# A fused gated-linear-attention and mixture-of-experts kernel: opening and bridge reordered, an early plan from five sequences, narrow and wide last tiles alternating, down-projections two tiles behind

**Profile.** The page is one execution under the profiler, slowest core; times in us unless marked ns, Lnnn a source line. Parts: engine busy times, 40 slices in busy tenths (PEclk is TensorE's granted clock), DMA queues, the critical chain, the costliest instruction groups (busy, mean ns, idle before and its releaser), DMA issues.

```text
span 631.8 us, 15261 instructions
## 1 busy us (share of the span) xinstructions
PE 553.4 (88%) x4441; PEld 451.1 (71%) x4442; DVE 426.6 (68%) x833; ACT 304.2 (48%) x631; POOL 397.2 (63%) x493
## 2 busy tenths in 40 slices
PE   0668898988999896598898999999999999999882
PEld 0246685867777785587786888888888888887661
DVE  3788898989899998365855556555665566556331
ACT  3427557475757564173542444444444544443440
POOL 1312435766758686456885777877787777777542
PEclk9869989799989899688998999999999999999997
DMA  7200516162534253522565233433344333424221
GB/s 252 87 2 0 161 41 215 63 220 92 198 116 152 83 168 118 183 87 86 159 130 84 45 61 50 67 61 62 48 65 67 59 56 53 59 42 55 41 24 19
DMA packets 43052, 57.31 MB, mean 91 GB/s; under 512 B 4226, under 2 KB 37506, under 8 KB 43010
## 3 DMA queue, kind: packets, MB, share of 16 engines
q1 hardware_dynamic: 29716, 38.96, 20.3%
q0 software_dynamic: 13296, 17.83, 17.1%
HBM read 32.10 MB, written 24.68 MB: 90 GB/s over the span
## 4 chain that ended last, share of the span: by engine, by line
PE 59%; DVE 21%; issue 7%; POOL 5%; DMA 3%; ACT 3%; POOLq 0%; DVEq 0%; SPq 0%; ACTq 0%
PE ps L581 31%; PE ps L595 14%; DVE ff L872 5%; PE ps L405 4%; DVE st L827 3%; PE ps L568 2%; PE ps L591 2%; POOL wes L1217 2%; PE ps L483 2%; DVE xr L954 1%; DVE ff L840 1%; POOL dispatched_rows L1201 1%; DVE qt L867 1%; POOL pw L1190 1%; DVE wes L945 1%
## 5 line engine op out<-in xcount | busy, mean ns | idle before, releaser
L581 PE MATMUL ps<-xT,wes 128*128 128x256 f16 (+1 forms) x1872 | 203.1, 265 | 4.3 <-DVE xT L1109 2.3
L581 PEld LDWEIGHTS ps<-xT,wes 128*128 x1872 | 173.6, 98 | 29.1 <-issue 6.7
L1276 POOL DMA_INDIRECT out<-vv,toks x71 | 118.3, 1666 | 76.8 <-DVE vv L1131 55.4
L1201 POOL DMA_INDIRECT dispatched_rows<-rows,dest x64 | 75.8, 1184 | 18.8 <-issue 18.8
L768 ACT ACTIVATE xT<-ps 128x512 f16<-128x512 f32 (+1 forms) x39 | 21.7, 558 | 113.4 <-PE ps L568 110.6
L776 ACT ACTIVATE kk<-ps,b1s 128x256 f32<-128x256 f32 (+1 forms) x80 | 36.2, 453 | 48.1 <-PE ps L581 44.4
L1117 DVE TENSOR_SCALAR ff<-ff 128x1024 f32<-128x1024 f32 (+1 forms) x20 | 12.8, 642 | 68.6 <-ACT ff L778 68.6
L405 PE MATMUL ps<-xT,wp 128*128 128x512 f16 x192 | 49.1, 410 | 11.0 <-ACT kk L722 5.9
L1117 DVE TENSOR_SCALAR at<-at 128x1024 f32<-128x1024 f32 (+1 forms) x19 | 12.8, 674 | 62.8 <-ACT at L778 62.8
L595 PE MATMUL ps<-wes,ots 128*128 x432 | 54.9, 278 | 0.0
L776 ACT ACTIVATE qq<-ps,b1s 128x256 f32<-128x256 f32 (+1 forms) x76 | 34.8, 458 | 39.5 <-PE ps L581 38.4
(11 more groups left out here) (168 smaller groups left out, 1119.8 us busy)
## 6 DMA issues: line engine op xcount, KB each, us to landing
wst<-we SPq DMA_DIRECT2D x24, 512.0 KB, 3.8
qt<-dispatched_rows SPq DMA_DIRECT2D x32, 260.0 KB, 2.8
xs<-x SPq DMA_DIRECT2D x8, 512.0 KB, 4.7
xr<-x SPq DMA_DIRECT2D x8, 512.0 KB, 5.6
out<-xr SPq DMA_DIRECT2D x8, 512.0 KB, 3.9
dispatched_rows<-pads SPq DMA_DIRECT2D x9, 260.0 KB, 3.7
out<-vv,toks POOLq DMA_INDIRECT x71, 3.9
dispatched_rows<-rows,dest POOLq DMA_INDIRECT x64, 3.5
```

Source lines behind the costliest of these rows:

```text
L581: mm = pe.matmul(bank(j)[:, g * RT:g * RT + i.rows], lhs, xTm(i)[:, 2 * c + k, :], start=n == 0, stop=n == len(terms) - 1)
L1201: pool.indirect_dma_start(rows_dram, bass.IndirectOffsetOnAxis(ap=dest[:, z.par, i, c_:c_ + 1], axis=0), rows_i[:, z.par, c_, :], None).th ...
L1276: pool.indirect_dma_start(out, bass.IndirectOffsetOnAxis(ap=toks[:, z.slot, s:s + 1], axis=0), y_of(z)[:, s], None, compute_op=ALU.add).th ...
```

**Old kernel.**

- median of 3 runs: 634.12 us (633.97 to 635.25)
- the profiled execution: 633.61 us, of which the span shown is 631.8 us
- mean granted TensorE clock: 0.945 of full speed
- busy: TensorE matmul / VectorE / GpSimd / ScalarE: 553.4 / 426.6 / 397.2 / 304.2 us

**Computes.**

```python
def gla(x):                       # on layernorm(x); 2 heads of 128
    q, f, v = silu(x @ Wq.T), sigmoid(x @ Wk.T), x @ Wv.T
    log_f, k = log_sigmoid(f), 1 - f
    for t in range(512):          # per head, S is 128 x 128
        S = exp(log_f[t])[:, None] * S + k[t][:, None] * v[t][None, :]
        o[t] = q[t] @ S
    return rmsnorm(o, norm_w) @ Wo.T

def moe(x):                       # on layernorm(x); 8 experts, 2 of them per token
    weights, sel = top_k(x @ gate_w, 2); weights = softmax(weights)
    h = swiglu(dense_1_w[e] @ x + dense_1_b[e])      # 512 hidden
    y = dense_2_w[e] @ h + dense_2_b[e]              # 256 out
    return sum over the two chosen experts of weight * y

x = x + gla(layernorm(x));  x = x + moe(layernorm(x))
```

**Change tried.** In the opening, VectorE now scales and splits the stacked projection weights, which ScalarE did in two passes before a VectorE subtraction; the transposes of x go chunk by chunk as each is normalised; and the key projection of sequence 1 moves to the end of the iteration before. The early plan moves from the bridge into iteration 6 and reads the counts of five sequences in place of six; the first tiles wait for the dispatch and output of five. In the bridge some steps change places. In the tile part, the last twelve tiles alternate narrow and wide (the very last two are narrow), the table entry of a tile is looked up through `ORDER`, all down-projections, results and adds run two tiles behind the up-projection, and the hardware loop covers 16 tiles in place of 24, the rest being unrolled.

```diff
+KNOWN = 5
+MIXED = 27
+ORDER = list(range(MIXED))
+for _n in range(NT - NW):
+    ORDER += [NW + _n] + ([MIXED + _n] if MIXED + _n < NW else [])
@@ Tile
-        self.rows = RT if c < NW else P
+        self.entry = self.n if c < MIXED else ORDER[c]
+        self.rows = RT if c < MIXED or ORDER[c] < NW else P
@@ sync: early_rows, one
-                    sp.wait_ge(disp[i], 16 * 2 * C * (NSEQ - 2) // 2)
+                    sp.wait_ge(disp[i], 16 * 2 * C * ((KNOWN + 1 - i) // 2))
...
                 if c == NSEQ - 1:
-                    early_rows(range(4))
+                    early_rows(range(2, 4))
...
+                if c == NSEQ - 2:
+                    early_rows(range(2))
@@ tensor: transposed_x, one
-                wait(pe, "xn_ready", b.upto(C))
-                for k in range(KD):
-                    for c in range(C):
+                for c in range(C):
+                    wait(pe, "xn_ready", b.upto(C, c + 1))
+                    for k in range(KD):
...
-                if p:
+                if p and c != 0:
                     project_heads(a, 1, "kp_done")
...
                     transposed_x(a1)
+                if c == -1:
+                    project_heads(a1, 1, "kp_done")
@@ tensor: tile, bridge
-                i, z = Tile(j, c), Tile(j, c - 1)
+                i, z = Tile(j, c), Tile(j, c - 2)
...
                 mixed(b)
-                ranks(z)
                 tile_transposed(early[1])
                 up(early[0], expert(early[0]))
+                ranks(z)
...
                     up(early[c], expert(early[c]))
+                    if c + 1 == EARLY:
+                        pe.wait_ge(S["plan_done"], PLAN)
+                        tile_transposed(early[EARLY])
                     down(early[c - 1], expert(early[c - 1]))
-                pe.wait_ge(S["plan_done"], PLAN)
-                tile_transposed(early[EARLY])
...
-            tile(0, EARLY)
-            pipelined(pe, 7, 30, tile, 4)
-            for c in range(31, NT - 1):
-                tile(0, c)
-            tile(0, NT - 1, t=False)
-            tile(0, NT, t=False, u=False)
+            tile(0, EARLY, d=False)
+            pipelined(pe, 7, 22, tile, 4)
+            for c in range(23, NT):
+                tile(0, c, t=c + 1 < NT)
+            for c in range(NT - 2, NT):
+                down(Tile(0, c), expert(Tile(0, c)))
@@ scalar
-            act.wait_ge(S["wq_in"], 16)
-            act.activation(wq_stage, wq_stage, ACT.Copy, scale=SW).then_inc(S["split_high"], 1)
-            act.wait_ge(S["split_high"], 1)
-            act.activation(wp[:, 0].rearrange("p q k d -> p (q k d)"), wq_stage, ACT.Copy).then_inc(S["split_high"], 1)
@@ vector: one
                     scaled_queries(a)
+                    if c == -1:
+                        low_half(a1)
                     inverse_decays(a, 0)
...
                     stats2(b)
+                if c == NSEQ - 2:
+                    early_plan()
                 if r:
                     route_b(z)
-                if n:
+                if n and c != -1:
                     low_half(a1)
@@ vector: the weight split, between one(0, -3) and one(0, -2)
-            dve.wait_ge(S["split_high"], 2)
-            dve.tensor_tensor(wp[:, 1].rearrange("p q k d -> p (q k d)"), wq_stage, wp[:, 0].rearrange("p q k d -> p (q k d)"),
-                              ALU.subtract).then_inc(S["split_low"], 1)
+            wp_high, wp_low = (wp[:, a].rearrange("p q k d -> p (q k d)") for a in range(2))
+            dve.wait_ge(S["wq_in"], 16)
+            dve.tensor_scalar(wp_high, wq_stage, SW, None, ALU.mult).then_inc(S["split_high"], 1)
+            dve.wait_ge(S["split_high"], 1)
+            dve.scalar_tensor_tensor(out=wp_low, in0=wq_stage, scalar=SW, in1=wp_high, op0=ALU.mult, op1=ALU.subtract)\
+                .then_inc(S["split_low"], 1)
@@ vector: bridge (results of tile c - 2 in tile, as on the other engines)
                 states(b)
-                early_plan()
                 low_weights(b, 0)
...
+                columns_low(early[4])
                 final_plan()
-                for c in range(3, EARLY):
-                    if c + 1 < EARLY:
-                        columns_low(early[c + 1])
-                    hidden(early[c])
-                    results(early[c - 1])
+                hidden(early[3])
+                results(early[2])
+                columns_low(early[5])
+                hidden(early[4])
+                results(early[3])
+                hidden(early[5])
                 columns_low(early[EARLY])
+                results(early[4])
@@ gpsimd: tile, bridge, end
-                scatter(Tile(j, c - 1))
+                if d:
+                    scatter(Tile(j, c - 2))
...
-                pool.wait_ge(S["x2_out"], 16 * (NSEQ - 2))
+                pool.wait_ge(S["x2_out"], 16 * KNOWN)
...
-            scatter(Tile(0, NT - 1))
+            for c in range(NT - 2, NT):
+                scatter(Tile(0, c))
```

More of the change, by code:

```diff
@@ L89, in upto_parts @@
             return self.upto(2 * per, 2 * per * (1 - back))
-        n = self.n + 1 - back
-        return per * (2 * min(n, NW) + max(n - NW, 0))
+        return per * sum(SR if e < NW else 1 for e in ORDER[0:max(self.n + 1 - back, 0)])
 def build_kernel(nc, x, wqkv, wo, norm_w, gate_w, we, b1, b2, cf, ch, pad, out):
@@ L323, in tile_in @@
                                ("w_ready", i.upto(WSTEPS, -3 * WSTEPS)))
-                row = sp.value_load(roff[0:1, bass.ds(i.n, 1)], min_val=0, max_val=SPARE)
+                row = sp.value_load(roff[0:1, bass.ds(i.entry, 1)], min_val=0, max_val=SPARE)
                 sp.dma_start(row_buffer(tile_words, i), rows_dram[bass.ds(row, i.rows), :].rearrange("(s p) n -> p s n", p=P)).then_inc(xg_in[i.slot], 16)
@@ L377, in _ @@
             tile_in(0, EARLY)
-            pipelined(sp, 7, 30, tile_in, 4)
-            for c in range(31, NT):
+            pipelined(sp, 7, 22, tile_in, 4)
+            for c in range(23, NT):
                 tile_in(0, c)
@@ L598, in expert, with tile @@
             def expert(i):
-                return pe.value_load(etab[0:1, bass.ds(i.n, 1)], min_val=0, max_val=E - 1)
-            def tile(j, c, t=True, u=True):
-                i, z = Tile(j, c), Tile(j, c - 1)
+                return pe.value_load(etab[0:1, bass.ds(i.entry, 1)], min_val=0, max_val=E - 1)
+            def tile(j, c, t=True, d=True):
+                i, z = Tile(j, c), Tile(j, c - 2)
                 if t:
                     tile_transposed(Tile(j, c + 1))
-                if u:
-                    up(i, expert(i))
-                down(z, expert(z))
+                up(i, expert(i))
+                if d:
+                    down(z, expert(z))
             def bridge():
@@ L771, in gated @@
             def gated(i):
-                e = act.value_load(etab[0:1, bass.ds(i.n, 1)], min_val=0, max_val=E - 1)
+                e = act.value_load(etab[0:1, bass.ds(i.entry, 1)], min_val=0, max_val=E - 1)
                 wait(act, "h_ready", i.upto(4, -4))
@@ L816, in _ @@
             tile(0, EARLY)
-            pipelined(act, 7, 30, tile, 4)
-            for c in range(31, NT - 1):
+            pipelined(act, 7, 22, tile, 4)
+            for c in range(23, NT - 1):
                 tile(0, c)
@@ L964, in stats2 @@
                 row_stats(b, xr, st2, mv2, "ln2_stats", "ln2_mv")
-            def one(j, c):
-                t, n, p, m, r = stages(c)
-                a2, a1, a, b, z = (Seq(j, c + 3 - q) for q in range(5))
-                if m:
-                    states(b)
-                if p:
-                    scan(a)
-                    queries(a)
-                    middles(a)
-                    scaled_queries(a)
-                    inverse_decays(a, 0)
-                if m:
-                    mean_square(b)
-                if p:
-                    inverse_decays(a, 1)
-                if m:
-                    low_weights(b, 0)
-                if r:
-                    route_a(z)
[L985 to L989, removed]
-                if n:
-                    low_half(a1)
-                if p:
-                    masks(a)
-                if m:
-                    low_weights(b, 2)
-                if t:
-                    stats1(a2)
@@ L1000, in _ @@
-            step, k = chain("setup", None, 0)
-            step(dve.memset(resets[:], 0.0), hold=False)
-            step(dve.memset(at[HALF:P, :, :, 0:HALF], 0.0), hold=False)
-            step(dve.memset(ones2[:], SW), hold=False)
-            step(dve.memset(starts(dd), 0.0))
-            one(0, -3)
-            dve.wait_ge(S["split_high"], 2)
-            dve.tensor_tensor(wp[:, 1].rearrange("p q k d -> p (q k d)"), wq_stage, wp[:, 0].rearrange("p q k d -> p (q k d)"),
-                              ALU.subtract).then_inc(S["split_low"], 1)
@@ L1009, in _ @@
-            one(0, -2)
-            dve.wait_ge(S["const_in"], 32)
-            dve.wait_ge(S["small_in"], 64)
```

(125 more changed lines are left out.)

**Predicted.** It took a latency chain across ScalarE, TensorE and VectorE to bound the opening, TensorE's wait for rows the bridge, and busy TensorE the wide tiles; -6 - 11 + 1.5 = -15.5 gave 618.5 us, range 611 to 627.

**Effect.** Change in run time: -1.1%.

The changed kernel takes 627.03 us in the median (622.21 to 632.02, 14 runs) against 632.84 us (630.84 to 635.25, 14 runs) before; the ratio is 0.9891, 95% interval 0.9873 to 0.9910, so about 6.9 us faster; gains in us, here and below, go by the ratio. Two of the changed kernel's runs (632.02 and 631.91 us) count as slow and are left out of the ratio; the medians of all runs lie 5.8 us apart. The forecast was 618.5 us (611 to 627).

What follows compares the result with a forecast made beforehand.

Steps and rivals of the forecast that it cites:

- the three places: Where the change was forecast to act: opening -6 us, bridge -11 us, end +1.5 us.
- the moved key projection would be hidden: Opening: sequence 1's key projection, 3.76 us, moves into the shadow of sequence 0's reciprocals.
- removing the wait for rows would be worth that wait: Bridge: TensorE's idling for sequence 5's dispatch (4.67 us) and the rows (2.76 us) goes, -7.4 us.
- 17 were forecast: Opening and bridge together: -6 us in the opening and -11 us in the bridge.
- 1 for GpSimd: Bridge: GpSimd, whose dispatches do not shrink, may give back 1 us.
- Opening, forecast -6: Opening: ScalarE's weight passes and the key projection save 6.7 us; VectorE's split and low half give about 1 back.
- The second term: Opening: sequence 1's key projection, 3.76 us, no longer starts only after sequence 0's reciprocals but runs in their shadow.
- busy without a gap between opening and bridge: Between opening and bridge: nothing is removed, since TensorE is busy without a gap there.
- Early plan, forecast -7.4 + 2.4: Bridge: dispatch and rows done an iteration earlier, -7.4 us; early plan ahead of masks in iteration 6 costs about 2.4.
- Final plan and tile 6, forecast -7: Bridge: some 5 us of waits at final plan and tile 6 go; tile 6's up-projection 5.24 us, not 7.15; -7.
- End, forecast +1.5: End: serial adds of three tiles after the last up-projection, +3 us; fewer small gaps between narrow tiles, -1.5 us.

**Why the prediction was wrong: less than half of the gain was there.**

The forecast was 15.5 us faster, and the kernel became about 6.9 us faster (ratio 0.9891, 0.9873 to 0.9910). The direction and the three places were right. Two steps failed: that the moved key projection would be hidden, and that removing the wait for rows would be worth that wait. The other terms were mis-sized, so opening and bridge gave less than forecast and the end cost more.

**Main cause of the outcome.** Opening and bridge together, with the old tile part, made the kernel 9.4 us faster (ratio 0.9852), where 17 were forecast; the new tile part, alone on the kernel before, made it 3.0 us slower (1.0047), where 1.5 were forecast. Together that is 6.4 us faster, within the interval of what was measured. The largest part of the gain is read from the traces in the bridge: from the start of the first tile's up-projection to the end of tile 6's, the kernel before took 68.6 us, and two profiles of the changed one 62.8 and 64.4. In the second of these, of a run of 626.31 us near the median, the parts add up so against before: 3.6 us earlier up to the last sequence's reciprocals (forecast 6 for the opening), 2.3 from there to the first up-projection (forecast 5 for the early plan, less 1 for GpSimd), 4.2 from there through tile 6 (forecast 7), and 2.7 longer from there to the end (forecast 1.5).

**Opening, forecast -6.** Two terms were added: 3 us for two ScalarE passes over the weights ahead of the first normalisation, and 3.8 us for the key projection of sequence 1 hidden behind sequence 0's reciprocals; about 1 us was taken back for VectorE's added work. The reciprocals of the last sequence start at 231.43 us before, and at 227.8 to 229.9 us in four profiles with the new opening, so the opening gave 1.6 to 3.6 us. The second term was the failure: with the key projection put back alone the kernel took 624.88 us (0.9876 of before), no slower than the changed one. There the reciprocals of the last sequence start 4.5 us earlier than before. VectorE, first before and then with the key projection put back:

```profile
231.43 3.35 DVE L872 RECIPROCAL ff<-ff 128x512 f32<-128x512 f32 x1
```

```profile
226.97 3.35 DVE L876 RECIPROCAL ff<-ff 128x512 f32<-128x512 f32 x1
```

So the rest of the new opening gave more than its 3 us, and the move of the key projection took some of that away again. VectorE, which the chain runs through, now waits for and makes the low half ahead of the reciprocals, 2.5 us, and nothing downstream starts earlier. The forecast needed to look at the engine that was to hide the work. It also held TensorE to be busy without a gap between opening and bridge; in the kernel before it was busy for 150.8 of the 166 us from 64 to 230. The gain of the opening came through all the same: 4.5 us at sequence 1's reciprocals and 4.5 at the last sequence's, with the key projection put back.

**Early plan, forecast -7.4 + 2.4.** The forecast took away TensorE's wait for the dispatched rows and charged the plan's 17 steps. The wait of 7.6 us did vanish. But the early plan from five sequences, alone on the kernel before, was worth 1.3 us (0.9979, 0.9956 to 1.0002) and not 5: the plan stands ahead of a routing step that the scores of sequence 7 wait for, and they waited 5.9 us there and 5.8 in the changed kernel. By the forecast's own count (17 steps, where 29 take 6.8 us) the plan would cost 4.0 us, not 2.4; it took 4.7 us from the start of its first step to the end of its last. What the forecast lacked was the consumer of the step behind the plan, and a collision: the last step of the plan, an operation on 6 numbers, ran as long as GpSimd's weight subtraction beside it. VectorE and GpSimd in the changed kernel:

```profile
243.94 0.17 DVE L993 TENSOR_SCALAR etab<-pt 128x6 int32<-128x6 f32 x1
244.15 2.06 DVE L994 TENSOR_SCALAR roff<-pt 128x6 int32<-128x6 f32 x1
246.12 0.18 DVE L940 TENSOR_TENSOR places<-ps,cnt 128x32 f32<-128x32 f32 x1
```

```profile
244.06 2.12 POOL L1233 TENSOR_TENSOR wes<-wst,wes 128x1024 f16<-128x1024 f32 x1
```

The step of the same form before it took 0.17 us, and the last step took 2.06 to 2.07 us in all five profiles with the plan at this place. It was tested whether the plan's place costs the time: moved behind the masks of the same iteration, its last step took 0.17 us and it left 1.3 us of the wait at the scores, but TensorE then waited 5.5 us for VectorE at the attention outputs, and the time (623.89 us, 0.9855 against 0.9871 of before) cannot be told from the changed kernel's. A plan behind `states`, where it stood before, but from five sequences, was not tried.

**Final plan and tile 6, forecast -7.** The mechanism was right. The columns of the fifth tile no longer wait for the final plan, tile 6 is transposed earlier, and its up-projection takes 5.4 to 5.5 us in place of 7.15. The size was too large: TensorE's waits for columns there came to 3.3 us (2.3 and 1.0), where the forecast had some 5, and one of 1.6 us for the columns of tile 6 stays. The stretch from the first up-projection to the end of tile 6's is 4.2 to 5.8 us shorter. It took 68.3 to 68.6 us in three profiles without the reordering, the early plan alone among them, and 62.8 to 64.4 in five with it, so it is the reordering that shortens it. It was not run alone.

**End, forecast +1.5.** The last up-projection ends earlier, but 24.4 us follow it instead of 15.7, 8.7 us more, where the forecast had 6.3 (the wide tile's down-projection of 3.3 moved behind it, and 3 for the adds). VectorE's list has the last tile's hidden values ahead of the results of the wide tile two before, and those hidden values reuse the buffer that this tile's down-projection reads; so the first of the three tiles' adds is issued only at 602.19 us, 6.3 us after the last up-projection. The gain ahead of it was better than forecast: from the end of tile 6's up-projection to that of the last it took 6.1 us less, where 4.8 were forecast. Narrow up-projections between wide tiles took 3.3 to 3.5 us, those among narrow tiles 4.2 to 4.4.

**Run to run.** The forecast had no term for the spread. The changed kernel's runs lie between 622 and 633 us; two profiles 4.1 us apart differ by 4.06 us at the start of tile 6 and by less than 0.1 us from there to the end. From 240 to 267 us the granted clock was 0.81 in one and 0.69 in the other, and the output projection of sequence 7 took 3.46 and 5.80 us. In both, TensorE stood still for 5.8 to 5.9 us at the scores, the clock fell to its lower level (1.2 GHz) during that wait, and it was back at the upper one (2.4 GHz) from 254 us on or soon after. So that wait alone does not make the difference. In the slower one it fell twice more, from about 261 to 267 us, with TensorE busy all the time, and from about 284 to 288. Why one execution falls again and the other does not stays open.

**What to carry to other kernels.**

Before work is moved to hide it, look at the list of the engine that is to hide it: what stands behind the moved piece there, and who waits for that. A wait that is taken from one place is worth only its distance to the next wait on the same engine: 7.6 us taken away here, alone, brought 1.3. With a chain of dependent adds at the end, count the links that remain behind the last big piece of work; a longer lag adds links, whatever it smooths ahead of them.

**What the hardware showed beside that.**

In several places small operations of GpSimd or VectorE were held up by a longer one of the other engine until it ended. In the opening the weight split on VectorE starts when the weights land, which differs from run to run, and GpSimd's two last steps of the statistics then take 0.25 us or far more. First profile of the changed kernel, VectorE and then GpSimd:

```profile
8.56 0.96 DVE L1043 TENSOR_SCALAR wp<-qt 128x1536 f16<-128x1536 f32 x1 [1.74 <-DMA qt<-wqkv]
9.56 1.76 DVE L1045 SCALAR_TENSOR_TENSOR wp<-qt,wp 128x1536 f16<-128x1536 f32 x1
```

```profile
8.73 0.89 POOL L1210 TENSOR_SCALAR rs<-pw 128x4 f32<-128x4 f32 x1
9.70 1.70 POOL L1212 TENSOR_SCALAR sh<-pw 128x4 f32<-128x4 f32 x1
```

The first normalisation, which waits for these steps, started at 11.43 us. With the key projection put back, the weights landed later, the same steps were done before the split began, and the normalisation started at 9.56 us:

```profile
9.60 0.96 DVE L1039 TENSOR_SCALAR wp<-qt 128x1536 f16<-128x1536 f32 x1 [2.54 <-DMA qt<-wqkv]
```

```profile
8.97 0.26 POOL L1206 TENSOR_SCALAR rs<-pw 128x4 f32<-128x4 f32 x1
9.31 0.22 POOL L1208 TENSOR_SCALAR sh<-pw 128x4 f32<-128x4 f32 x1
```

Both long steps of GpSimd end within 0.1 us of the VectorE operation beside them (9.52 and 11.32 us), and the plan's step on VectorE, above, ended with GpSimd's at 246.2 us. The Trainium skill's page "SBUF — State Buffer", section "SBUF: two separate sides", says that the port pair which the two engines share is an exclusive lock: a GpSimd operation, or a VectorE operation that runs in a two-port mode or has two inputs in SBUF (the latter only against a GpSimd operation that reads SBUF), has it for its whole instruction if it starts first. The trace agrees in these pairs: 0.22 us became 1.70, and 0.17 became 2.06. It does not everywhere: beside a GpSimd power operation that ran from 242.04 to 243.09 us, the seven steps of the plan that started meanwhile took their usual 0.16 to 0.21 us.
